# Softmax sums turned by 32x32 block transposes in a transformer block with adaptive layer norm

### What does this kernel compute?

```python
h = _layernorm(x) * (1 + ca) + sa
q, k = _rope(h @ Wq), _rope(h @ Wk); v = h @ Wv          # 32, 8, 8 heads of width 16
scores = einsum('bkgqd,bkmd->bkgqm', qg, k) / sqrt(16)
attn = softmax(where(causal, scores, -inf), axis=-1)
out = einsum('bkgqm,bkmd->bkgqd', attn, v)               # then back to (b, s, 512)
x = x + ga * (out @ Wo)
h = _layernorm(x) * (1 + cb) + sb
x1, x2 = split(h @ w12.T + b12)
x = x + gb * ((silu(x1) * x2) @ w3.T + b3)
```

### Which lines change?

`norm` no longer handles the sums as a 128x512 tile. Each bank is transposed as it stands, in blocks of 32x32, from PSUM into `zt`; in that order one column in 32 holds the sums of a head for 32 queries. The reciprocal is taken of these columns alone (128x32 numbers) into `rz`, and a third block transpose, whose input reads each number 16 times with a stride of zero, lays them out on the 128 partitions as `zb`. The shuffle is gone, and so are ScalarE's second copy in `keep` and VectorE's sum of the two banks' sum rows. The fused multiply-add that merges the channels of bank 1 into `o_sb` is one instruction of 512 elements in place of two of 256. TensorE writes bank 0 again after its transpose (before: after ScalarE's copies), and bank 1 after its transpose and the fused multiply-add. A scratch area for DMA descriptors gets a size of its own.

```diff
-        z_sb = sb("z_sb", [P, G * P])
+        zt = sb("zt", [P, NH, G * P])
+        rz = sb("rz", [P, NH, G * P // 32])
+        zb = sb("zb", [P, G * P])
...
                     nc.scalar.activation(o_sb[:, n % 2], pv_ps[0][:], ACT.Copy, scale=halves_sb[:, 0:1]).then_inc(kept, 1)
-                    if n:
-                        act.wait_ge(o_ready, 2 * n)
-                    nc.scalar.activation(z_sb[:], pv_ps[0][:], ACT.Copy, scale=halves_sb[:, 1:2]).then_inc(kept, 1)
...
                     dve.wait_ge(pv_done, NU * b + LAST_PV[qt][1] + 1)
-                    dve.wait_ge(kept, 2 * n + 2)
+                    dve.wait_ge(kept, n + 1)
+                    done = 5 * n
+
+                    for h in range(NH):
+                        nc.vector.transpose(zt[:, h], pv_ps[h][:]).then_inc(norm_step, 1)
+                    nc.vector.scalar_tensor_tensor(o_sb[:, n % 2], pv_ps[1][:], halves_sb[:, 1:2], o_sb[:, n % 2],
+                                                   ALU.mult, ALU.add).then_inc(norm_step, 1)
+
+                    sums = zt[:].rearrange("p h n -> p (h n)")[:, 16:16 + 2 * 496].rearrange("p (h n) -> p h n", h=NH)[:, :, 0:496:32]
+                    dve.wait_ge(norm_step, done + 2)
+                    nc.vector.reciprocal(rz[:], sums).then_inc(norm_step, 1)
+                    dve.wait_ge(norm_step, done + 4)
+                    nc.vector.transpose(zb[:], rz[:].rearrange("p h c -> p c h").unsqueeze(3).to_broadcast([P, G * P // 32, NH, 16])).then_inc(norm_step, 1)
+                    dve.wait_ge(norm_step, done + 5)
                     for c in range(2):
-
-                        w, k = slice(c * 2 * P, (c + 1) * 2 * P), 8 * n + 4 * c
-
-                        nc.vector.scalar_tensor_tensor(z_sb[:, w], pv_ps[1][:, w], halves_sb[:, 0:1], z_sb[:, w],
-                                                       ALU.mult, ALU.add).then_inc(norm_step, 1)
-                        nc.vector.scalar_tensor_tensor(o_sb[:, n % 2, w], pv_ps[1][:, w], halves_sb[:, 1:2], o_sb[:, n % 2, w],
-                                                       ALU.mult, ALU.add).then_inc(norm_step, 1)
-                        dve.wait_ge(norm_step, k + 1)
-                        nc.vector.reciprocal(z_sb[:, w], z_sb[:, w]).then_inc(norm_step, 1)
-                        dve.wait_ge(norm_step, k + 3)
-                        nc.vector.stream_shuffle(z_sb[:, w], z_sb[:, w], SWAP).then_inc(norm_step, 1)
-                        dve.wait_ge(norm_step, k + 4)
-                        nc.vector.tensor_tensor(o_sb[:, n % 2, w], o_sb[:, n % 2, w], z_sb[:, w], ALU.mult).then_inc(o_ready, 1)
+                        w = slice(c * 2 * P, (c + 1) * 2 * P)
+                        nc.vector.tensor_tensor(o_sb[:, n % 2, w], o_sb[:, n % 2, w], zb[:, w], ALU.mult).then_inc(o_ready, 1)
...
                     if first and before:
-                        if h == 0:
-                            pe.wait_ge(kept, 2 * before)
-                        else:
-                            pe.wait_ge(norm_step, 8 * before - 2)
+                        pe.wait_ge(norm_step, 5 * (before - 1) + (1 if h == 0 else 3))
...
-    nc = bacc.Bacc("TRN2", target_bir_lowering=False, num_devices=1)
+    nc = bacc.Bacc("TRN2", target_bir_lowering=False, num_devices=1, dynamic_dma_scratch_size=2048)
```

More of the change, by code:

```diff
@@ L38 @@
 LAST_PV = [[max(u for u in range(NU) if UNITS[u][:2] == (qt, h)) for h in range(NH)] for qt in range(NT)]
-SWAP = [(p + 16) % 32 for p in range(32)]
 FIRST = """
```

### What does the profiler show before the change?

One profiled execution on the slowest core, in us unless ns is written; L12 is line 12 of the kernel. 1 busy time (PEld: TensorE's weight loads), 2 busy tenths in 40 slices (PEclk: granted clock), 3 DMA queues, 4 the chain that ended last, 5 costly groups with the idle time before them and its releaser, 6 DMA issues.

```text
span 340.5 us, 4684 instructions
## 1 busy us (share of the span) xinstructions
PE 275.5 (81%) x1696; PEld 190.4 (56%) x1696; DVE 245.1 (72%) x443; ACT 127.3 (37%) x197; POOL 122.0 (36%) x94
## 2 busy tenths in 40 slices
PE   1689177687878799898799998988979898847894
PEld 0276025572125589776267788733658773436893
DVE  6226245999699999965999998269998717896222
ACT  1003010244762103298721143996201499420120
POOL 6006200636940234146604342474133045215303
PEclk9979859977599989999999999999978999977999
DMA  7992899735260000752201119310030000001001
GB/s 213 404 387 93 109 119 330 323 98 61 51 92 2 0 34 3 95 77 36 62 0 52 44 28 126 40 47 31 2 93 0 4 3 33 0 0 64 0 0 63
DMA packets 19358, 27.39 MB, mean 80 GB/s; under 512 B 3328, under 2 KB 12672, under 8 KB 18824
## 3 DMA queue, kind: packets, MB, share of 16 engines
q1 hardware_dynamic: 19336, 27.10, 33.4%
HBM read 16.92 MB, written 2.11 MB: 56 GB/s over the span
## 4 chain that ended last, share of the span: by engine, by line
DVE 35%; PE 25%; issue 19%; POOL 10%; DMA 5%; ACT 3%; SPq 2%; POOLq 0%; DVEq 0%
DVE z_sb L669 8%; PE gen_ps L859 8%; DVE mx L637 6%; PE gen_ps L757 4%; PE sc_ps L791 2%; DVE h_t L598 2%; DMA wmod_sb<-in_wmod 2%; DVE z_sb L671 2%; DVE o_sb L673 2%; DVE z_sb L664 2%; SPq L350 2%; DVE shuf L612 2%; DVE o_sb L666 2%; DVE o_lo L679 2%; PE sc_ps L787 2%
## 5 line engine op out<-in xcount | busy, mean ns | idle before, releaser
L859 PE MATMUL gen_ps<-h_t,wmod_sb 128*128 128x128 f32 x512 | 61.6, 281 | 2.4 <-issue 1.5
L859 PEld LDWEIGHTS gen_ps<-h_t,wmod_sb 128*128 128x128 f32 x512 | 60.4, 197 | 5.1 <-DVE a_t L707 2.8
L637 DVE TENSOR_REDUCE mx<-sc_ps 128x4 f32<-128x1024 f32 (+1 forms) x48 | 57.2, 1214 | 0.9 <-PE sc_ps L791 0.8
L491 ACT ACTIVATE probs<-sc_ps 128x1024 f32<-128x1024 f32 x48 | 46.2, 1022 | 11.7 <-PE sc_ps L816 9.8
L422 POOL TENSOR_SCALAR_AFFINE_SELECT probs<-probs 128x2048 f32<-128x2048 f32 x16 | 32.3, 2019 | 37.6 <-ACT probs L491 37.6
L787 PE MATMUL sc_ps<-mask_sb,ident_sb 128*128 128x256 bf16 (+1 forms) x96 | 31.4, 327 | 15.3 <-DVE mx L637 11.5
L408 POOL TENSOR_TENSOR raw<-raw,rope_sb 128x512 f32<-128x512 f32 (+1 forms) x12 | 15.1, 1258 | 53.6 <-DVE shuf L612 53.6
L757 PE MATMUL gen_ps<-h_t,wq_sb 128*128 128x256 f32 x128 | 30.7, 397 | 2.3 <-DVE h_t L598 2.3
L707 DVE SCALAR_TENSOR_TENSOR a_t<-gen_ps,b_sb,act_s 128x128 f32<-128x128 f32 x32 | 9.7, 345 | 29.6 <-ACT act_s L532 29.5
L532 ACT ACTIVATE act_s<-gen_ps,b_sb 128x128 f32<-128x128 f32 x32 | 10.0, 364 | 51.4 <-PE gen_ps L859 51.3
L838 PE MATMUL pv_ps<-probs,v 128*32 128x512 f32 x192 | 26.1, 639 | 3.1 <-DVE o_sb L666 1.5
(11 more groups left out here) (86 smaller groups left out, 499.3 us busy)
## 6 DMA issues: line engine op xcount, KB each, us to landing
wmod_sb<-in_wmod SPq DMA_DIRECT2D x12, 512.0 KB, 11.3
q_st<-pieces SPq DMA_DIRECT2D x24, 128.0 KB, 5.0
wmod_sb<-pieces SPq DMA_DIRECT2D x24, 128.0 KB, 4.4
x_sb<-in_x SPq DMA_DIRECT2D x4, 512.0 KB, 9.8
wmod_sb<-in_w SPq DMA_DIRECT2D x1, 2048.0 KB, 13.9
gate_sb<-gate_dram SPq DMA_DIRECT2D x8, 256.0 KB, 3.6
out<-x_sb SPq DMA_DIRECT2D x8, 256.0 KB, 2.0
k_st<-pieces SPq DMA_DIRECT2D x24, 64.0 KB, 2.9
```

Source lines behind the costliest of these rows:

```text
L491: nc.scalar.activation(probs[:, n % 3, j:j + 2], sc_ps[:, j:j + 2], ACT.Exp, scale=DH ** -0.5).then_inc(exp_done, 1)
L637: nc.vector.reduce_max(mx[:, qt, part * heads:(part + 1) * heads], sc_ps[:, 2 * (s % 2):2 * (s % 2) + 2].rearrange("p b n -> p (b n)").rea ...
L859: last = nc.tensor.matmul(bank[:, s * S + m * P:s * S + (m + 1) * P], w12_sb[:, k, col:col + P], h_t[1][:, k, t * P:(t + 1) * P], start=(k ...
```

### How fast was the old version?

| what | before |
|---|---|
| time, median of 3 runs (lowest to highest) | 342.84 us (342.61 to 344.3) |
| span of the profiled execution | 340.5 us |
| busy: TensorE (PE) | 275.5 us, 81% |
| busy: VectorE (DVE) | 245.1 us, 72% |
| busy: ScalarE (ACT) | 127.3 us, 37% |
| busy: GpSimd (POOL) | 122.0 us, 36% |
| chain that ended last, by engine | DVE 35%, PE 25%, issue 19%, POOL 10% |
| of it, lines of `norm` | L669 8%; L671, L673, L664 and L666 2% each |

### What did the forecast say?

The prediction took VectorE to bind at the normalisations. Some 3 us for each middle image and 3 to 4 us each for the first and last were summed to 12 us, giving 331 us, range 325 to 338 us.

### Did it help?

New time over old: 0.9556, so faster.

The changed kernel takes 326.4 us (median of 4 runs, 325.28 to 327.34) against 342.77 us before (4 runs, 342.61 to 344.3). The ratio is 0.9556, 95% interval 0.9513 to 0.9599: faster by 4.0 to 4.9%, 16.4 us by the medians. The kernel before was timed 19 more times beside the first experiments, 339.98 to 345.33 us with a median of 342.25; against that the gain is 15.9 us, so half a microsecond of it hangs on which executions were drawn. One of the 19, at 345.33 us, counts as slow and is left out of the ratios.

What follows compares the result with a forecast made beforehand.

Steps and rivals of the forecast that it cites:

- VectorE binds where the change acts: In the windows of one image's two normalisations VectorE is busy 7.85 of 8 and 9.85 of 10 us, so it binds.
- The durations: Each normalisation falls from about 7.5 to 4.4 us on VectorE, giving back about 3 us, the eight 24 us.
- ScalarE's copies lie off the path: In the normalisations ScalarE loses eight copies, which were claimed to be off the path; no size given.
- What reaches the end: Over the four images, not all of VectorE's 24 us reaches the end; the sum is 12 us.
- Middle images: Some 3 us each: about 1 us in the first window (ScalarE limits), 1.5 to 2 in the second (TensorE binds next).
- First image: Its two normalisations stand back to back behind little other work; a gain of 3 to 4 us.
- Last image: The normalisations of the last image give 3 to 4 us.
- The rival: In each normalisation, f32 transposes at half rate or less, 1.4 us each: about 345 us; slower by over 0.5% had 0.06.

Runs made afterwards that it cites:

- the first experiments: Four follow-ups: short reciprocal or smaller DMA scratch area in the kernel before, wide reciprocal or ScalarE's second copy put back into the changed one: 327.47, 341.32, 340.56, 326.18 us.

### Why was the prediction right, and where its sum was off?

**Main cause.** The gain is VectorE's time in the wide reciprocal. The old kernel took the reciprocal of 128x512 numbers, of which each sum stood there 16 times, in two instructions of 1739 ns; the new one takes it of 128x32 in 336 ns. With the reciprocal alone shortened to 32 of 256 columns in the old kernel, and everything else of it kept, the time was 327.47 us against 342.25; the change has 326.4 us against 342.77, and the two gains can't be told apart. With the wide reciprocal put back into the new kernel behind its transposes it was 340.56 us, no different from before (ratio 0.9985, 0.9947 to 1.0022). The block transposes are the means to pack the sums. They are not cheaper than what they replace: three of about 0.7 us stand against two shuffles of 0.44 and two additions of the sum rows of 0.48.

**VectorE binds where the change acts: right.** It was busy 9.85 of 10 us there before, and 24 us less on it were forecast; the profile shows 25.0 us (245.1 to 220.1).

**The durations: right.** The transpose was estimated at 685 ns from another operation of 512 elements in PSUM and took 688; the reciprocal at 0.35 us, 0.336; the joined multiply-add at 0.74, 0.705. A normalisation was put at 7.5 us before and 4.4 after; from its first instruction to the next step it took 6.76 and 3.65. Both are too long by 0.7 to 0.8 us. Some 0.45 us of it is the multiply, put at its mean of 648 ns, which holds collisions with GpSimd that most instances don't have (0.42 us each in this normalisation); the rest is that an instruction which waits for nothing starts 0.07 to 0.09 us before the one in front of it ends. In the difference, 3.1 us, this cancels.

**ScalarE's copies lie off the path: right.** With the second copy put back, the changed kernel took 326.18 us, against 326.4 without it.

**What reaches the end: right in kind, too small in size.** The forecast was 12 us (its terms add up to 11 to 14), and 16.4 came. Its terms, by the lead, the time by which the new trace reaches the same instruction earlier than the old one:

- Middle images, "some 3 us" each: 1.35 us (6.03 to 7.38) and 2.8 us (7.38 to 10.16): together two thirds of what was forecast. Of the two normalisations of such an image the first was put at 1 us and gave 0.3 to 0.4, as the next step of VectorE there waits for ScalarE, as the forecast had it: it waits 3.1 us for `a_hi` in the one image and 2.7 in the other. The second was put at 1.5 to 2 us and gave 3.1 at first, and 0.7 to 2.1 of it went back in the stretch behind, in which TensorE is busy 11.50 of 11.50 us in the second image. That TensorE would bind next was the forecast's mechanism.
- First image, 3 to 4 us: about right. The lead behind it is 6.0 us, but 2.9 of that stood before its first normalisation, from the clock of these two executions, so the trace shows 3.2. The changed kernel with ScalarE's second copy put back, which had a lead of 1.2 us there, came to 6.1, so it gained 5.0. The change's own share is 3 to 5 us by these two. With 3.2 us for it the four images add up to 13.9 us, with 5.0 to 15.8, against 16.4 by the medians. Most of it came across the second normalisation, 3.1 us, and in the stretch behind: in the old trace TensorE was busy 7.75 of 10 us there with a granted clock of 0.83, in the new one 9.30 of 9.30 us with 1.00.
- Last image, 3 to 4 us: 6.6 (10.16 to 16.80), the term that was mis-sized most. The forecast said of the first image that little other work stands beside its normalisations and gave no reason for the last, for which it took half of the 6.2 us that VectorE saves. TensorE had been busy 13.33 of 20 us in that stretch of the old trace, so it had room. The old kernel with the short reciprocal in the last image alone gained 5.5 us (4.6 to 6.4) of the 5.6 that it took from VectorE, while with it in the first three images alone the gain was 8.9 us (7.8 to 10.0) of 16.8. These 5.5 us are more than the 3 to 4 that the forecast gave the last image for a larger saving.

**The rival**, transposes of f32 at half the rate and 345 us, fell with the 688 ns.

### What carries over to other kernels?

Before an instruction of several ns per element, count how many of its elements are copies of one another: a reciprocal costs some 6 ns per column here and a pass that only moves data 1.3 (688 ns for 512), so packing the numbers and spreading them again with three moving passes pays. What a microsecond taken from the busiest engine is worth depends on the stage: read, for each stretch, how busy the second busiest engine is. Where it was busy 9.5 of 10 us, in the middle images, 1.35 and 2.8 us of the 6.2 that VectorE saved were left at the next image; where it was busy 13.3 of 20 nearly all of it reached the end. And read the same instruction at the same place in several traces before a lead is put down to the change: here 2.9 us of it stood before the first changed instruction.

### What did the runs show of the hardware?

The reciprocal's time grows with the columns, all on 128 partitions: 252 ns for 16, 336 for 32, 1739 for 256, which is (1739 - 336) / 224 = 6.3 ns a column between the last two.

A 32x32 transpose reads its input with a stride of zero at nearly full rate: 712 ns out of SBUF for 512 elements of which 32 are different, 688 for 512 different ones out of PSUM.

VectorE's multiply of two SBUF operands (128x256) takes 424 ns at best in the kernel before, and 2141 at worst. The longest lies beside a select of GpSimd. The timeline of the last image's first normalisation before:

```profile
289.26 2.01 POOL L422 TENSOR_SCALAR_AFFINE_SELECT probs<-probs 128x2048 f32<-128x2048 f32 x1 [0.45 <-ACT probs L491]
289.41 2.14 DVE L673 TENSOR_TENSOR o_sb<-o_sb,z_sb 128x256 f32<-128x256 f32 x1
```

and the same place after:

```profile
278.86 2.01 POOL L423 TENSOR_SCALAR_AFFINE_SELECT probs<-probs 128x2048 f32<-128x2048 f32 x1 [0.25 <-ACT probs L492]
279.13 2.34 DVE L673 TENSOR_TENSOR o_sb<-o_sb,zb 128x256 f32<-128x256 f32 x2
```

Both times the multiply that starts inside the select ends just behind it (291.55 against 291.27 us; 281.14 for the first of the two against 280.87). The Trainium skill has this rule: "SBUF — State Buffer", section "SBUF: two separate sides", says that a VectorE operation with two SBUF inputs and a GpSimd operation that reads SBUF exclude each other for a whole instruction. The trace agrees, as the multiply reads `o_sb` and the sums from SBUF and the select reads `probs` there. It also shows that shortening the work ahead of the multiply moves it into or out of such a collision: its mean was 648 ns before, 569 after, and 767 in the old kernel with the short reciprocal, where 1.9 us of the 22.3 saved were lost that way. No run took the select away, so this is read from the traces and not tried.
